# Layer 0's short chunk moved to the front of each block and packed into two matmuls, with four shifted slots instead of five

### What does this kernel compute?

```python
def _cin_layer(X0, Xi, W, b):
    H = W.shape[0]
    F0_, Fi = (X0.shape[1], Xi.shape[1])
    Wr = W.reshape(H, F0_, Fi)
    return jnp.einsum('hjk,bjd,bkd->bhd', Wr, X0, Xi) + b[None, :, None]
...
e = jnp.stack([tbl_0[ids[:, 0]], ..., tbl_38[ids[:, 38]]], axis=1)   # (1024, 39, 16)
Xi = X0 = e
for W, b in [(W0, b0), (W1, b1), (W2, b2)]:      # H = 128 each
    Xi = _cin_layer(X0, Xi, W, b)
    res.append(Xi.sum(axis=2))
z = jnp.concatenate(res, axis=1)
h = jnp.concatenate([z, dense_ctx], axis=1)
h = jnp.maximum(h @ W_top1 + b_top1, 0.0)
h = jnp.maximum(h @ W_top2 + b_top2, 0.0)
y = h @ W_top3
```

### Which lines change?

The short chunk (distances 18 and 19) becomes chunk 0 of a block, and its slot is loaded with distances 18, 19 and 18 again, 117 rows. Its weights are rearranged once at the start, with two moves within SBUF and a copy. The matmul at the chunk's own place takes all 117 rows of the high products: the high weights of 18 and 19, and the low weights of 18. The second matmul stands at the end of layer 0 and reads a new tile, `prods_rest`: 78 rows of low products, and under them the 39 rows of high products of distance 19, which ScalarE's DMA queue moves there in every block. ScalarE waits for that move ahead of the rounding of chunk 2. The slots of shifted rows go from five to four.

```diff
--- before.py
+++ after.py
@@ -51,7 +51,7 @@
 PARTS = 5
 EARLY = 30
 ACT_LOADS = (1, 3)
-SLOTS = 5
+SLOTS = 4
 
 PRODUCT_AT = {2 * c - 1: c for c in range(1, CHUNKS0)}
 LOW_AT = {2 * c + 1: c for c in range(CHUNKS0)}
@@ -61,12 +61,17 @@
 Z2_AT = {i: range(13 * i, 13 * i + 13) for i in range(3)}
 
 
+SHORT = CHUNKS0 - 1
+PAIRED = NF * (SHIFTS - 3 * SHORT)
+
+
 def shifts0(c):
-    return range(3 * c, min(3 * c + 3, SHIFTS))
-
-
-def rows0(c):
-    return NF * len(shifts0(c))
+
+    return (SHIFTS - 2, SHIFTS - 1, SHIFTS - 2) if c == 0 else range(3 * c - 3, 3 * c)
+
+
+def weights0(c):
+    return SHORT if c == 0 else c - 1
 
 
 def terms_before(c, chunks):
@@ -115,6 +120,7 @@
         prods = [sb(f"prods{i}", [ROWS0, COLS]) for i in range(2)]
         prods_hi = [sb(f"prods_hi{i}", [ROWS0, COLS], F32R) for i in range(2)]
         prods_lo = [sb(f"prods_lo{i}", [ROWS0, COLS], F32R) for i in range(2)]
+        prods_rest = sb("prods_rest", [ROWS0, COLS], F32R)
         x1_hi = [sb(f"x1_hi{i}", [P, COLS], F32R) for i in range(2)]
         x1_lo = [sb(f"x1_lo{i}", [P, COLS], F32R) for i in range(2)]
 
@@ -149,6 +155,9 @@
         s_w0sum = sem("w0_folded")
         s_w0hi = sem("w0_hi_ready")
         s_w0lo = sem("w0_lo_ready")
+        s_w0moved = sem("w0_short_low_rows_moved")
+        s_w0short = sem("w0_short_high_rows_copied")
+        s_highmoved = sem("short_products_hi_moved")
         s_bsum = sem("bias_sums_ready")
         s_spread = sem("rows_turned")
         s_x0 = sem("x0_turned_rows_stored")
@@ -285,6 +294,11 @@
             sp.dma_start(wt3[:], t["wt3"]).then_inc(s_top_w, 16)
             sp.dma_start(bt1[:], t["bt1"]).then_inc(s_top_w, 16)
             sp.dma_start(bt2[:], t["bt2"]).then_inc(s_top_w, 16)
+            sp.wait_ge(s_w0lo, 1)
+            sp.dma_start(w0_hi[PAIRED:ROWS0, SHORT, :].bitcast(F32),
+                         w0_lo[0:NF, SHORT, :].bitcast(F32)).then_inc(s_w0moved, 16)
+            sp.dma_start(w0_lo[PAIRED:ROWS0, SHORT, :].bitcast(F32),
+                         w0_lo[NF:PAIRED, SHORT, :].bitcast(F32)).then_inc(s_w0moved, 16)
             sp.wait_ge(s_zeroed, 2)
             sp.dma_start(wt1_dense[0:D, :], t["wt1_dense"]).then_inc(s_top_w, 16)
             for k in range(CHUNKS0 + SLOTS):
@@ -459,8 +473,15 @@
                 act.wait_ge(s_prods, k + 1)
                 if k >= 2:
                     act.wait_ge(s_l0, k - 1)
-                r = rows0(c)
-                act.activation(prods_hi[k % 2][0:r, :], prods[k % 2][0:r, :], ACT.Copy).then_inc(s_high, 1)
+                if c == 2:
+                    act.wait_ge(s_highmoved, 16 * (m + 1))
+                act.activation(prods_hi[k % 2][:], prods[k % 2][:], ACT.Copy).then_inc(s_high, 1)
+                if c == 0:
+                    act.wait_ge(s_high, k + 1)
+                    if m:
+                        act.wait_ge(s_l0, CHUNKS0 * m)
+                    act.dma_start(prods_rest[PAIRED:ROWS0, :].bitcast(F32),
+                                  prods_hi[k % 2][NF:PAIRED, :].bitcast(F32)).then_inc(s_highmoved, 16)
 
             def store_x0t(m):
                 act.wait_ge(s_turned, m + 1)
@@ -603,17 +624,19 @@
                 dve.wait_ge(s_shifted[k % SLOTS], shifted_count(k))
                 if k >= 2:
                     dve.wait_ge(s_low, k - 1)
-                r = rows0(c)
                 g, blk = divmod(m, BLOCKS)
-                dve.tensor_tensor(prods[k % 2][0:r, :], x0_shifted[0:r, k % SLOTS, :],
-                                  x0[g % 2][0:r, blk * COLS:(blk + 1) * COLS], ALU.mult).then_inc(s_prods, 1)
+                dve.tensor_tensor(prods[k % 2][:], x0_shifted[:, k % SLOTS, :],
+                                  x0[g % 2][:, blk * COLS:(blk + 1) * COLS], ALU.mult).then_inc(s_prods, 1)
 
             def low(m, c):
                 k = CHUNKS0 * m + c
                 dve.wait_ge(s_high, k + 1)
                 dve.wait_ge(s_prods, k + 1)
-                r = rows0(c)
-                dve.tensor_tensor(prods_lo[k % 2][0:r, :], prods[k % 2][0:r, :], prods_hi[k % 2][0:r, :].bitcast(F32),
+                if c == 0 and m:
+                    dve.wait_ge(s_l0, CHUNKS0 * m)
+                r = PAIRED if c == 0 else ROWS0
+                out = prods_rest if c == 0 else prods_lo[k % 2]
+                dve.tensor_tensor(out[0:r, :], prods[k % 2][0:r, :], prods_hi[k % 2][0:r, :].bitcast(F32),
                                   ALU.subtract).then_inc(s_low, 1)
 
             def split_x1(m):
@@ -657,6 +680,8 @@
             dve.wait_ge(s_w0sum, 1)
             dve.wait_ge(s_w0hi, 1)
             dve.tensor_tensor(w0_lo[:], w0_raw, w0_hi[:].bitcast(F32), ALU.subtract).then_inc(s_w0lo, 1)
+            dve.wait_ge(s_w0moved, 32)
+            dve.tensor_copy(w0_lo[0:PAIRED, SHORT, :], w0_hi[0:PAIRED, SHORT, :]).then_inc(s_w0short, 1)
             dve.wait_ge(s_w1hi, 1)
             for i, fields in enumerate(FIELDS):
                 dve.wait_ge(s_w1ps, i + 1)
@@ -727,13 +752,17 @@
                     pe.wait_ge(s_x1hi, m)
                     pe.wait_ge(s_x1lo, m)
                     pe.wait_ge(s_z0, m)
-                r = rows0(c)
+                w = weights0(c)
                 pe.wait_ge(s_high, k + 1)
-                pe.matmul(ps_x1[:], w0_hi[0:r, c, :], prods_hi[k % 2][0:r, :], start=(c == 0), stop=False)
-                pe.matmul(ps_x1[:], w0_lo[0:r, c, :], prods_hi[k % 2][0:r, :], start=False, stop=False)
-                pe.wait_ge(s_low, k + 1)
-                pe.matmul(ps_x1[:], w0_hi[0:r, c, :], prods_lo[k % 2][0:r, :], start=False,
-                          stop=(c == CHUNKS0 - 1)).then_inc(s_l0, 1)
+                ins = pe.matmul(ps_x1[:], w0_hi[:, w, :], prods_hi[k % 2][:], start=(c == 0), stop=False)
+                if c:
+                    pe.matmul(ps_x1[:], w0_lo[:, w, :], prods_hi[k % 2][:], start=False, stop=False)
+                    pe.wait_ge(s_low, k + 1)
+                    ins = pe.matmul(ps_x1[:], w0_hi[:, w, :], prods_lo[k % 2][:], start=False, stop=False)
+                if c == CHUNKS0 - 1:
+                    pe.wait_ge(s_highmoved, 16 * (m + 1))
+                    ins = pe.matmul(ps_x1[:], w0_lo[:, SHORT, :], prods_rest[:], start=False, stop=True)
+                ins.then_inc(s_l0, 1)
 
             def layer1(n, p, c):
                 w = len(FIELDS[c]) * H
@@ -821,6 +850,8 @@
                 turn_first(i)
             turn_x0t(0)
             pe.wait_ge(s_w0lo, 1)
+            pe.wait_ge(s_w0moved, 32)
+            pe.wait_ge(s_w0short, 1)
             for c in range(CHUNKS0):
                 if c < ROUNDS:
                     if c == 0:
```

### What did one profiled run look like?

How to read it: one execution, slowest core, us unless ns; L and a number is a source line. 1 busy time by engine, 2 the same in 40 slices (tenths; PEclk the granted TensorE clock), 3 DMA queues, 4 the chain that set the end, 5 groups by cost and what they waited for, 6 DMA issues and landing times.

```text
span 1327.6 us, 22844 instructions
## 1 busy us (share of the span) xinstructions
PE 1265.9 (95%) x6318; PEld 1031.6 (78%) x6318; DVE 1003.4 (76%) x2962; ACT 939.0 (71%) x3078; POOL 954.8 (72%) x988
## 2 busy tenths in 40 slices
PE   2599999999999999999999999999999999999997
PEld 1477777887888888888888888888888888888776
DVE  2089789868896789958896698967898689867870
ACT  3167778668886778867886678857887578866781
POOL 7788789857896788857897678867889245544562
PEclk9699999999999999999999999999999999999998
DMA  6245656655665466645666466645556546653441
GB/s 235 39 105 113 118 129 142 129 100 116 132 130 108 92 133 136 136 90 108 143 130 126 87 132 134 130 91 109 124 125 133 111 97 140 129 116 77 92 92 28
DMA packets 107707, 153.95 MB, mean 116 GB/s; under 512 B 57672, under 2 KB 63056, under 8 KB 107324
## 3 DMA queue, kind: packets, MB, share of 16 engines
q0 software_dynamic: 28416, 86.47, 35.3%
q1 hardware_dynamic: 78852, 65.55, 18.6%
q10 hardware_dynamic: 312, 0.48, 0.1%
HBM read 10.22 MB, written 0.00 MB: 8 GB/s over the span
## 4 chain that ended last, share of the span: by engine, by line
PE 82%; POOL 7%; ACT 4%; SPq 4%; issue 2%; DMA 1%; DVE 0%; POOLq 0%; DVEq 0%
PE part L752 20%; PE part L756 19%; PE part L753 19%; POOL gathered L327 6%; PE ps_top L775 5%; PE ps_x L732 3%; PE ps_misc L766 3%; PE ps_x L735 3%; PE ps_x L733 3%; ACT terms L500 2%; SPq L255 2%; PE ps_top L787 2%; ACT pair_sums L482 1%; SPq L268 1%; PE ps_top L796 1%
## 5 line engine op out<-in xcount | busy, mean ns | idle before, releaser
L500 ACT ACTIVATE terms<-part,x_t 128x128 f32<-128x128 f32 x2560 | 702.0, 407 | 273.2 <-PE part L756 270.0
L644 DVE SCALAR_TENSOR_TENSOR terms<-part,x_t,terms 128x128 f32<-128x128 f32 x2304 | 643.1, 343 | 140.9 <-PE part L756 131.1
L752 PE MATMUL part<-w_hi,x_hi 128*128 128x512 f32 (+1 forms) x1280 | 510.6, 399 | 5.6 <-DVE terms L644 5.1
L756 PE MATMUL part<-w_hi,x_lo 128*128 128x512 f32 (+1 forms) x1280 | 498.3, 389 | 0.0
L753 PE MATMUL part<-w_lo,x_hi 128*128 128x512 f32 (+1 forms) x1280 | 497.7, 389 | 0.0
L327 POOL DMA_INDIRECT gathered<-in_tbl,ids x312 | 355.9, 1141 | 72.1 <-issue 58.1
L752 PEld LDWEIGHTS part<-w_hi,x_hi 128*128 128x128 f32 x1280 | 241.1, 188 | 68.5 <-DVE terms L644 18.4
L756 PEld LDWEIGHTS part<-w_hi,x_lo 128*128 128x128 f32 x1280 | 240.8, 188 | 51.3 <-DVE x_lo L621 0.3
L753 PEld LDWEIGHTS part<-w_lo,x_hi 128*128 128x128 f32 x1280 | 241.6, 189 | 46.5
L348 POOL TENSOR_TENSOR terms<-terms 128x640 f32<-128x640 f32 x128 | 200.5, 1578 | 42.2 <-DVE prods L608 32.1
L608 DVE TENSOR_TENSOR prods<-x_shifted,x 117x512 f32<-117x512 f32 (+1 forms) x224 | 162.3, 725 | 16.6 <-DMA x_shifted<-x 16.2
(11 more groups left out here) (58 smaller groups left out, 871.5 us busy)
## 6 DMA issues: line engine op xcount, KB each, us to landing
terms<-terms POOLq DMA_DIRECT2D x128, 640.0 KB
x_shifted<-x SPq DMA_DIRECT2D x634, 78.0 KB
gathered<-in_tbl,ids POOLq DMA_INDIRECT x312, 2.3
x<-x SPq DMA_DIRECT2D x62, 78.0 KB
x<-gathered SPq DMA_DIRECT2D x273, 8.0 KB
pair_sums<-in_w SPq DMA_DIRECT2D x1, 2496.0 KB, 10.0
w<-in_w SPq DMA_DIRECT2D x1, 2496.0 KB
wt<-in_wt SPq DMA_DIRECT2D x1, 768.0 KB
```

The lines of the kernel that those rows point to most:

```text
L500: ins = act.activation(terms[p][q][:, unit(i), :], part[:, k * H:(k + 1) * H], ACT.Copy, scale=x0_t[n % 2][:, 2 * p + q, j:j + 1])
L644: dve.scalar_tensor_tensor(out=total, in0=parts[group_of(n, p, c, q) % PARTS][:, k * H:(k + 1) * H], scalar=x0_t[n % 2][:, 2 * p + q, j:j ...
L752: pe.matmul(out, hi, w1_hi[:, f, :], start=True, stop=False)
L756: pe.matmul(out, lo, w1_hi[:, f, :], start=False, stop=True).then_inc(s_part, 1)
```

### How fast was the old version?

| what | before |
| --- | --- |
| time, median of 3 | 1328.62 us |
| the profiled execution's own time | 1329.43 us |
| its span in the trace | 1327.6 us |
| TensorE matmul, busy | 1265.9 us (95%), 6318 matmuls |
| VectorE, busy | 1003.4 us (76%) |
| ScalarE, busy | 939.0 us (71%) |
| GpSimd, busy | 954.8 us (72%) |
| granted TensorE clock, mean | 0.985 |
| the chain that ended last, TensorE's share | 82% |

### Did it help?

New time over old: 1.0146, so slower.

| | before | after |
| --- | --- | --- |
| median of 4 runs | 1328.86 us | 1347.72 us (1345.92 to 1352.46) |
| ratio to before, 95% interval | | 1.0146 (1.0118 to 1.0175) |
| profiled execution | 1329.43 us | 1346.40 us |
| its span | 1327.6 us | 1344.6 us |

A forecast was written before the change was run, and what follows sets the result against it. The prediction took TensorE to bound the kernel where the change acts. It summed 1328.6 - 12.2 (removed matmuls) + 1 (block 0's rounding) + 1 (later shifted loads) = 1318.4, said 1318 us, range 1314 to 1325.

The forecast's parts named there:

- a wait in ScalarE's order: Block 0: the third chunk's rounding waits for the moved rows, charged 1 us.
- 0.8 us of issue time per block: ScalarE issuing one transfer per block, beside TensorE: about 0.8 us in a block of some 39 us.
- later shifted loads: Four slots start each shifted load one chunk later; some waits grow and a little reaches TensorE, estimate 1 us.
- The saving: Layer 0 on TensorE: one 78-row matmul fewer in 31 blocks, 31 x 0.394 = 12.2 us off the path.
- The way to a slower time: Late shifted loads or moved rows stall VectorE or ScalarE in most blocks, some 1335 us; slower given 0.10.
- A multiply over 117 rows: VectorE's terms do not grow: a multiply over 117 rows takes as long as one over 78.
- the moves of weight rows at the start: At the start VectorE waits for two moves behind large weight loads; 31.9 us of later idle time hides that.

### Why was the prediction wrong?

It forecast 1318 us, faster; the change gave 1347.72 us against 1328.86, 1.5% slower.

- **Main cause: a wait in ScalarE's order, priced for the first block only.** In every block a transfer on ScalarE's DMA queue moves 39 rows of the short chunk's high products, 78 KB, and the rounding of the third chunk (chunk 2) waits for it. The prediction charged this wait in the first block alone, 1 us, and otherwise only 0.8 us of issue time per block beside TensorE. But there are two high-part buffers, so the short chunk's is written again two chunks later, and in every block the move has to land some 5.6 us after its issue. In the trace it was late in 14 of 32 blocks, and ScalarE stood 30.0 us. Six blocks paid for it: together they were 15.2 us longer than undisturbed blocks of the changed kernel, those without a new wait (13.8 us longer than before, and 6 x 0.23 us of saving lost). Of these 15.2 us 7.9 are TensorE's waits for the rounding, and an estimated 5.1 the lower clock behind the three worst halts (granted 0.956 over three blocks of 115.6 us together). To win space for a further buffer, some runs let the second top layer read the first one's weights; the changed kernel with that alone took 1346.5 us. With a buffer of its own for the short chunk as well, the move still made, it took 1329.1 us: 17.4 us less, with four slots. With five slots the same step was worth 9.9 us (1335.2 to 1325.3).
- **Why the move is late.** Shortly before it GpSimd issues the fold, two transfers of 640 KB that add one half of ScalarE's terms onto the other. Issued 1.3 to 1.8 us ahead of the move, they went with landings 7.4 to 10.4 us after its issue in the ten blocks with the longest waits; issued behind it, with no wait. With the fold put behind the move and nothing else changed, the 30.0 us of waits became 1.0 us (the time rose to 1362.0 us for another reason: GpSimd's adds, now later too, collided with VectorE's subtractions). The trace's records of the move's 39 packets show where the time goes. In block 28 the first packet started 4.7 us after the issue and the last ended 8.8 us after it; in block 21, with the fold issued behind the move, these were 1.5 and 2.0 us. A packet itself took 0.1 us in both. The Trainium skill, page "DMA: Bandwidth & Descriptors", section "Queues, rings and completion order", says that a transfer's semaphore increment lands only after every earlier write of the same DMA engine, across its queues. That rule can account for little here: the last increment came 1.0 us behind the last packet in block 28 and 0.6 us in block 21, while the packets themselves were 6.8 us later. Which of the 16 DMA engines a packet ran on the trace does not tell, so how the move's packets stand among the folds' is not shown.
- **Second cause: four slots.** The prediction charged 1 us for later shifted loads. While SyncE stores the gathered rows of the second group (128 batch rows) between the loads, in blocks 2 and 3, a load issued between 135.5 and 138.8 us reached VectorE at 146.4 us and TensorE stood 8.7 us; the kernel before had four shorter waits there, 4.9 us on TensorE. The kernel before with four slots alone took 3.7 us more; in the changed kernel, five slots instead of four gave 11.3 us back with ScalarE's wait in place and 3.8 us without it. The two causes are not additive. One reason shows in the traces: in the 6 us behind a halt of 2.1 us in the changed kernel the granted clock was 0.72, and 24 matmuls started; behind a halt of 2.5 us at the same place with five slots it was 1.00, and 30 started. Why the clock fell in one and not in the other stays open.
- **The saving was mis-sized.** The prediction took 0.394 us for a removed matmul, its duration in the profile, so 12.2 us in 31 blocks. Matmuls overlap: in the kernel before one starts 0.23 us after the other. Undisturbed blocks became 0.23 us shorter, 7.1 us in 31 blocks, and with both losses undone the kernel gained 4.0 us (ratio 0.9971, 0.9962 to 0.9981). The Trainium skill, page "TensorE: Matmul & The Clock Gate", section "Wait — 56ns, not 53.3ns?", gives 215.7 ns between the starts of back-to-back matmuls over 512 columns at full clock; here, with a weight load for each, 232 ns were measured (median in the kernel before).
- **The way to a slower time was named, and given 1 chance in 10.** It was said that late shifted loads or moved rows would stall VectorE or ScalarE in most blocks, for 0.6 us a block more than is saved, 1335 us. Both were late. Not most blocks but eight of 32 paid on TensorE, and the worst of those paid about 4 us each.
- **What held.** A multiply over 117 rows takes no longer than one over 78 (median 0.683 and 0.680 us in the kernel before), 32 matmuls fell away, and the moves of weight rows at the start hid: block 0's `x_hi`, the end of its layer 0, came 0.7 us later.

The profiled execution's 2.0 us behind the last block are not explained; with the shared weights alone, that stretch was 67.6 us against 68.7 before and 70.7 in the changed kernel.

### What carries over to other kernels?

Price a removed matmul by the distance of two starts, not by its duration. A small transfer within SBUF that an in-order engine waits for needs a place in time measured against the largest transfer in flight: find what else is issued just ahead of it, or give its source a buffer that nobody needs back soon. Space taken from a ring of loads to pay for a new tile cost time where the loading queue also had other rows to store, and nowhere else in the kernel before (+5.0 us in blocks 2 and 3, every other block within 0.1 us).

### What did the runs show of the hardware that was not expected?

- VectorE's subtraction of two SBUF operands over 512 columns, 0.68 us alone, took 2.29 us when a GpSimd add of 1.58 us began 0.15 us behind it (0.68 + 1.58 = 2.26): the two did not share, VectorE paid for the whole add. The Trainium skill, page "SBUF — State Buffer", section "Who interferes with whom", says that a VectorE instruction with two SBUF inputs contends with a GpSimd instruction that reads SBUF. It also says that the port pair they share is an exclusive lock. The trace agrees with both.
- A move of 78 KB took up to 10.4 us to be seen by the engine that waits for it, with 1.3 MB of folds issued 1.8 us ahead. Its packets took 0.1 us each; what was late was their start.
- TensorE's clock can turn a short halt into twice its length: block 28 of the changed kernel halted 2.1 us and lost 4.2 us against an undisturbed block, the starts of matmuls behind the halt for a while 0.43 us apart instead of 0.23, the lower of the two levels (1.2 GHz). With five slots the same block halted 2.5 us, the clock stayed at the upper level, and the block lost 3.0 us. The changed kernel's mean granted clock was 0.977 against 0.985.
